# Two of sixteen query groups of an L1 attention move from VectorE to ScalarE, and row scatters are spread over three stages

**Profiler page.** The page is one execution under the profiler, slowest core; times in us unless marked ns, Lnnn a source line. Parts: engine busy times, 40 slices in busy tenths (PEclk is TensorE's granted clock), DMA queues, the critical chain, the costliest instruction groups (busy, mean ns, idle before and its releaser), DMA issues. The chain is left out here.

```text
span 12618.1 us, 140467 instructions
## 1 busy us (share of the span) xinstructions
PE 7456.7 (59%) x55587; PEld 4143.2 (33%) x55587; DVE 6520.1 (52%) x8339; ACT 2988.3 (24%) x5420; POOL 6241.6 (49%) x6469
## 2 busy tenths in 40 slices
PE   5998999999928966977777776555740000000006
PEld 3665666666615633222222222233230000000002
DVE  5788688100008982469999998244441111111123
ACT  2333433333413322322222222122210000000002
POOL 0004777777760002557777777100005777777770
PEclk8998999999968975999999999656755555555557
DMA  4001000101100000000000000100001111111120
GB/s 163 18 18 32 25 30 20 31 20 36 29 8 18 21 8 28 1 1 2 2 2 2 2 2 2 1 0 0 1 1 21 20 20 20 20 20 20 20 43 7
DMA packets 269296, 230.57 MB, mean 18 GB/s; under 512 B 213979, under 2 KB 252171, under 8 KB 262862
## 3 DMA queue, kind: packets, MB, share of 16 engines
q1 hardware_dynamic: 61806, 190.57, 4.5%
q0 software_dynamic: 206880, 31.52, 4.3%
HBM read 161.07 MB, written 60.59 MB: 18 GB/s over the span
## 5 line engine op out<-in xcount | busy, mean ns | idle before, releaser
L2043 POOL DMA_INDIRECT sorted<-by_row_rows,by_row_idx x2112 | 2033.8, 963 | 2045.4 <-SPq L57 1177.5
L2129 POOL DMA_INDIRECT sorted<-r_rows,r_pos x2112 | 2053.4, 972 | 1705.4 <-PE bank L589 1063.1
L2270 POOL DMA_INDIRECT g_g<-table,g_el x2112 | 2012.7, 953 | 643.6 <-issue 643.6
L1755 DVE TENSOR_TENSOR a_top<-bank,a_k 128x2048 f32<-128x2048 f32 x1024 | 2254.2, 2282 | 8.2 <-PE bank L1917 4.2
L2383 PE MATMUL bank<-sc_ident,g_tail 128*20 128x128 f32 x3 | 0.8, 401 | 2698.6 <-PEq L65 2698.6
L1917 PE MATMUL bank<-a_top,sc_pick_row 128*32 128x512 f32 x8192 | 1099.5, 617 | 526.3 <-DVE a_top L1755 502.4
L570 PE MATMUL bank<-f_space,f_proj 128*128 128x512 f32 x2048 | 981.7, 603 | 380.2 <-DVE f_qa L772 377.9
L2301 DVE TENSOR_TENSOR g_a<-g_g,g_flag 128x256 f32<-128x256 f32 x33 | 26.0, 789 | 2152.6 <-DMA g_g<-table,g_el 2152.6
L2118 DVE TENSOR_TENSOR_SCAN r_work<-r_hit,r_base 128x528 f32<-128x528 bf16 x772 | 1017.4, 1318 | 27.6
L589 PE MATMUL bank<-f_space,f_to_y 112*128 112x512 f32 x2048 | 967.0, 600 | 19.7 <-ACT f_space L681 19.7
L2383 PEld LDWEIGHTS bank<-sc_ident,g_tail 128*20 128x20 f32 x3 | 0.3, 107 | 2698.7 <-issue 2698.7
(11 more groups left out here) (481 smaller groups left out, 12239.7 us busy)
## 6 DMA issues: line engine op xcount, KB each, us to landing
f_wm<-folded SPq DMA_DIRECT2D x16, 4608.0 KB
sorted<-r_rows,r_pos POOLq DMA_INDIRECT x2112
sorted<-by_row_rows,by_row_idx POOLq DMA_INDIRECT x2112, 2.1
g_g<-table,g_el POOLq DMA_INDIRECT x2112, 2.6
states<-g_st SPq DMA_DIRECT2D x33, 768.0 KB, 3.4
fp_raw<-t_modes SPq DMA_DIRECT2D x4, 2304.0 KB, 15.4
folded<-fp_turned SPq DMA_DIRECT2D x16, 576.0 KB, 9.2
folded<-fp_crossed SPq DMA_DIRECT2D x16, 576.0 KB, 10.0
```

Source lines behind the costliest of these rows:

```text
L1755: v.tensor_tensor(top[:, n % RD].rearrange("p q (h s) -> p q h s", s=S), q, kk, ALU.max).then_inc(top_done, 1)
L2043: p.indirect_dma_start(out=self.dst, out_offset=bass.IndirectOffsetOnAxis(ap=self.idx[:, k:k + 1], axis=0), in_=self.rows[:, k, :], in_off ...
L2129: p.indirect_dma_start(out=self.dst, out_offset=bass.IndirectOffsetOnAxis(ap=self.pos[:, k // PART_STEPS, at:at + 1], axis=0), in_=self.ro ...
L2270: p.indirect_dma_start(out=g[:, c % GB, j, :], out_offset=None, in_=d["table"], in_offset=bass.IndirectOffsetOnAxis(ap=el[:, at, 0:1], axi ...
```

**Timings so far.**

| | before |
|---|---|
| median of 3 runs, us | 12638.33 (12622.26 to 12638.41) |
| profiled execution: time / span, us | 12619.86 / 12618.1 |
| TensorE (PE) busy, share of the span | 7456.7 us, 59% |
| VectorE (DVE) busy | 6520.1 us, 52% |
| ScalarE (ACT) busy | 2988.3 us, 24% |
| GpSimd (POOL) busy | 6241.6 us, 49% |
| TensorE weight load (PEld) busy | 4143.2 us, 33% |
| VectorE max operations of the L1 attention, L1755 | 2254.2 us, x1024 |

**Reference program.**

```python
def _L1_attn_ref(x, wqv_w, wqv_b, wk, fanin_w, fanin_b):   # x: [128, 64, 64], 8 heads
    ...
    q, vf, vb = (v[:, :, :h], v[:, :, h:2 * h], v[:, :, 2 * h:])
    k = x[:, :, None, :] * wk[None, None]
    a = _l1_scores(q, k)             # -sum_w |q[b,s,h,:] - k[b,t,h,:]| / sqrt(w)
    a = jnp.concatenate([a, jnp.zeros((b, 1, t, h), a.dtype)], axis=1)
    a = jax.nn.softmax(a, axis=1)[:, :t]
    ...                              # two weighted sums, sigmoid gate, dense, residual
```

**Change tried.**

- `ACT_SLOTS = 2`: of the 16 steps of a tile, VectorE makes the first 14. The last 2 are made by ScalarE as relu(q - k) in a buffer `over`, with 8 activations (one for each head, 128x64) for each of 4 queries, 64 in a tile, cut in 8 parts that stand between its other work. As max(q, k) = k + relu(q - k), the constant `minus_image` gets +1 in place of -1 for these queries.
- ScalarE needs the query as a bias in SBUF: `hold` copies those of both slots out of PSUM, one activation per tile, and VectorE waits for it (`qs_ready`) in place of the queries' matmuls (`q_done`).
- TensorE makes the next tile's queries after step 11 in place of 13, and steps 14 and 15 wait for `over_done`.
- The scatters, in the same order of edges, are issued 352 beside `e0`, 25 a tile beside the L1 attention (1600), and the last 160 beside the next experts stage, `e1`, which had none.

```diff
@@ -1151,20 +1151,23 @@
                                              gt_turned, gt_moved, u_done, u_moved, g_spread, gated, y_done, y_moved, o_done, o_used, *_, loaded, sent0, sent1):
 
             if beside is not None:
-                @block.sync
-                def _(sp):
-                    beside.fetch_all(sp, loaded)
+                scatter, first_send, sends = beside
+                if first_send == 0:
+                    @block.sync
+                    def _(sp):
+                        scatter.fetch_all(sp, loaded)
 
                 @block.gpsimd
                 def _(p):
-                    p.wait_ge(loaded, 32)
-                    rounds = FIRST_SENDS // STEP_SENDS
+                    if first_send == 0:
+                        p.wait_ge(loaded, 32)
+                    rounds = sends // STEP_SENDS
                     for n in range(rounds):
                         if n < 2 * GS:
                             p.wait_ge(xt_moved, n // 2 + 1)
                         else:
                             p.wait_ge(y_done, (n - 2 * GS) * GS * units // (rounds - 2 * GS) + 1)
-                        beside.send_some(p, n * STEP_SENDS, STEP_SENDS, (sent0, sent1)[n % 2])
+                        scatter.send_some(p, first_send + n * STEP_SENDS, STEP_SENDS, (sent0, sent1)[n % 2])
                     p.wait_ge(sent0, 16 * STEP_SENDS * (rounds // 2))
                     p.wait_ge(sent1, 16 * STEP_SENDS * (rounds // 2))
 
...
@@ -1647,14 +1650,17 @@
             add_stage(t, h, h, x[:])
 
 
-TILE_SENDS = 28
-FIRST_SENDS = 320
+TILE_SENDS = 25
+FIRST_SENDS = 352
+ACT_SLOTS = 2
 STEP_SENDS = 4
 
 
 def l1_attention(t, wq, wk, wvf, wvb, fan, fan_b, by_row):
 
     nc, NH, Q4, I16, RD, GP = t.nc, 8, 4, 16, 3, 8
+    V16 = I16 - ACT_SLOTS
+    step_of = lambda n: n // V16 * I16 + n % V16
     GROUPS = TILES // GP
     SENDS = 8
     with ExitStack() as ctx:
...
@@ -1671,6 +1677,8 @@
         vf = sb("vf", [P, 2, NH, 2, D])
         vb = sb("vb", [P, 2, 2, 4, D])
         top = sb("top", [P, RD, Q4, NH * S])
+        over = sb("over", [P, ACT_SLOTS, Q4, NH, S])
+        qs = sb("qs", [P, 2, ACT_SLOTS, NH * Q4])
         ex = sb("ex", [P, 512])
         ln = sb("ln", [P, 512])
         a = sb("a", [P, 2, NH, S])
...
@@ l1_attention @@
             @block.gpsimd
             def _(p):
                 for k in range(TILES):
-                    p.wait_ge(top_done, I16 * k + 1)
+                    p.wait_ge(top_done, V16 * k + 1)
                     by_row.send_some(p, FIRST_SENDS + k * TILE_SENDS, TILE_SENDS, sent[k % SENDS])
                 for one in sent:
                     p.wait_ge(one, 16 * TILE_SENDS * TILES // SENDS)
...
@@ -1745,11 +1753,11 @@
                 scaled(0)
                 for k in range(TILES):
                     v.wait_ge(ks_done, k + 1)
-                    v.wait_ge(q_done, k + 1)
-                    for i in range(I16):
-                        n = k * I16 + i
+                    v.wait_ge(qs_ready, k + 1)
+                    for i in range(V16):
+                        n = k * V16 + i
                         if n >= RD:
-                            v.wait_ge(sum_done, n - RD + 1)
+                            v.wait_ge(sum_done, step_of(n - RD) + 1)
                         q = q_b[k % 2][:, :].rearrange("p (h q i) -> p i q h", h=NH, q=Q4)[:, i].unsqueeze(3).broadcast_to([P, Q4, NH, S])
                         kk = ks[:, k % 2].unsqueeze(1).broadcast_to([P, Q4, NH, S])
                         v.tensor_tensor(top[:, n % RD].rearrange("p q (h s) -> p q h s", s=S), q, kk, ALU.max).then_inc(top_done, 1)
...
@@ -1762,7 +1770,7 @@
                             scaled(g + 1)
                         if g >= 1 and r == 1 and i == 4:
                             gated(g - 1)
-                        if g >= 1 and r == 1 and i == 14:
+                        if g >= 1 and r == 1 and i == 13:
                             add(g - 1)
                 gated(GROUPS - 1)
                 add(GROUPS - 1)
...
@@ -1791,6 +1799,24 @@
                         last = act.activation(ks[:, k % 2, e, :], xk[:, k // GP % 2, k % GP, :], ACT.Copy, scale=wk[:, e:e + 1])
                     last.then_inc(ks_done, 1)
 
+                def over_keys(k, part):
+                    slot, q = part // Q4, part % Q4
+                    if part == 0:
+                        act.wait_ge(qs_ready, k + 1)
+                        act.wait_ge(ks_done, k + 1)
+                    if q == 0 and k >= 1:
+                        act.wait_ge(sum_done, I16 * (k - 1) + V16 + slot + 1)
+                    for e in range(NH):
+                        at_q = e * Q4 + q
+                        last = act.activation(over[:, slot, q, e, :], ks[:, k % 2, e, :], ACT.Relu, scale=-1.0, bias=qs[:, k % 2, slot, at_q:at_q + 1])
+                    if q == Q4 - 1:
+                        last.then_inc(over_done, 1)
+
+                def hold(k):
+                    act.wait_ge(q_done, k + 1)
+                    held = q_b[k % 2][:, :].rearrange("p (n i) -> p i n", i=I16)[:, V16:I16, :]
+                    act.activation(qs[:, k % 2], held, ACT.Copy).then_inc(qs_ready, 1)
+
                 def squares(g):
                     act.wait_ge(centred, g + 1)
                     act.activation(sq[:], x[:, :, 0, :], ACT.Square).then_inc(squared, 1)
...
@@ -1851,29 +1877,46 @@
                 turned_in(0, 0)
                 keys(0)
                 turned_in(0, 1)
+                hold(0)
+
+                def over_some(k, lo, hi):
+                    if k < TILES:
+                        for part in range(lo, hi):
+                            over_keys(k, part)
+
                 for k in range(TILES + 1):
                     g, r = k // GP, k % GP
                     if k >= 1:
                         exp1(k - 1)
+                    over_some(k, 0, 1)
+                    if k >= 1:
                         log(k - 1)
+                    over_some(k, 1, 2)
                     if g >= 1 and r == 1:
                         gate(g - 1)
                     if k >= 1:
                         exp2(k - 1)
                     if g + 1 < GROUPS and r == 3:
                         squares(g + 1)
+                    over_some(k, 2, 4)
                     if k < TILES:
                         values(k)
                     if g + 1 < GROUPS and r == 3:
                         root(g + 1)
                     if k >= 1:
                         move(k - 1)
+                    over_some(k, 4, 5)
                     if k < TILES:
                         backs(k)
                     if k + 1 < TILES:
                         keys(k + 1)
+                    over_some(k, 5, 6)
                     if k >= 1:
                         outs(k - 1)
+                    over_some(k, 6, 7)
+                    if k + 1 < TILES:
+                        hold(k + 1)
+                    over_some(k, 7, 8)
                     if g + 1 < GROUPS and 5 <= r < 7:
                         turned_in(g + 1, r - 5)
                 gate(GROUPS - 1)
...
@@ -1897,7 +1940,8 @@
                 def queries(k):
                     pe.wait_ge(xt_moved, k // 4 + 1)
                     if k >= 2:
-                        pe.wait_ge(top_done, I16 * (k - 1))
+                        pe.wait_ge(top_done, V16 * (k - 1))
+                        pe.wait_ge(over_done, ACT_SLOTS * (k - 1))
                     for e in range(NH):
                         for m in range(2):
                             last = pe.matmul(q_b[k % 2][m * D:(m + 1) * D, e * S:(e + 1) * S], wq[:, e * D:(e + 1) * D], own_xt(k, m), start=True, stop=True)
...
@@ -1911,10 +1955,14 @@
                     pe.matmul(sums[k % 2][:, :], xq[:, k // GP % 2, k % GP, :], wsum[:].unsqueeze(2).broadcast_to([D + 1, NH, S]), start=False, stop=False, skip_group_check=True)
 
                 def step(k, i):
-                    n = k * I16 + i
-                    pe.wait_ge(top_done, n + 1)
+                    n = k * V16 + i
+                    if i < V16:
+                        pe.wait_ge(top_done, n + 1)
+                    else:
+                        pe.wait_ge(over_done, ACT_SLOTS * k + i - V16 + 1)
                     for q in range(Q4):
-                        last = pe.matmul(sums[k % 2][32 * q:32 * q + 32, :], t.pick_row[:, i, :], top[:, n % RD, q, :], start=False, stop=(i == I16 - 1), skip_group_check=True)
+                        rhs = top[:, n % RD, q, :] if i < V16 else over[:, i - V16, q].rearrange("p h s -> p (h s)")
+                        last = pe.matmul(sums[k % 2][32 * q:32 * q + 32, :], t.pick_row[:, i, :], rhs, start=False, stop=(i == I16 - 1), skip_group_check=True)
                     last.then_inc(sum_done, 1)
 
                 def den(k):
...
@@ -1985,7 +2033,7 @@
                                 values(k)
                             if i == 8:
                                 backs(k)
-                            if i == 13 and k + 1 < TILES:
```

(14 more changed lines are left out.)

**Forecast.** VectorE was taken to pace the L1 attention stage: 282 us saved by 128 fewer max operations, less 19 us of stalls, gives -263 us, so 12375 us. Range 12345 to 12450 us.

**Outcome.** Faster: a run takes 2.1% less time than it did.

| | before | after |
|---|---|---|
| median, us | 12638.37 (8 runs, 12622.26 to 12644.83) | 12365.21 (8 runs, 12355.45 to 12371.77) |
| ratio after / before | | 0.9785, 95% interval 0.9775 to 0.9796 |
| span of the profiled execution, us | 12618.1 | 12371.9 |

The kernel is 273 us faster (258 to 284 us by the interval).

The account below looks back on a forecast made before the run.

Parts of the forecast that it names:

- The main cause: L1 attention: VectorE sets the pace; 128 fewer max operations at 2.20 us save 282 us, all on the path.
- The second condition: L1 attention: GpSimd's scatters per tile, cut from 28 to 25, need 31.5 us, level with VectorE's new tile.
- What is given back: L1 attention: TensorE's later steps and tiles where ScalarE also does gate or root cost 0.3 us per tile, 19 us.
- the ring of three buffers: L1 attention, between tiles: it lets VectorE run only 6.6 us ahead while two TensorE steps of 1.07 us follow step 13.
- ScalarE's room: L1 attention: 64 Relu activations add 16 us to ScalarE's 10.1 us per tile, 26 of 31.5 us.
- The rival for a slower kernel: L1 attention: ScalarE's in-order chain exceeds the tile, VectorE waits for copied queries; 12675 us in all; chance of slower 0.03.
- The moved scatters: Experts stages: 192 scatters moved out are hidden, 32 more in the first, 160 (202 us) beside the second.

Follow-up runs that it names:

- e0: Not a run: the experts stage ahead of the L1 attention; 590.9 us with 352 scatters beside it, 591.8 us with 320.
- e1: Not a run: the experts stage behind the L1 attention, given the last 160 scatters by the change; 297 to 304 us from trace to trace.

**Why the prediction was right.**

**The main cause.** The kernel is faster because VectorE's max operations pace the L1 attention, and the change takes 2 of 16 away from VectorE in each of 64 tiles. They follow each other almost without a gap, before (5.9 us idle of 2301.2) and after (17.5 of 2032.1). The 128 operations at 2.20 us were forecast to save 282 us on the path; the group's busy time fell from 2254.2 to 1972.8 us, by 281.4, and the stretch from first to last maximum from 2298.9 to 2029.8 us. The kernel came out at 12365 us where 12375 (12345 to 12450) was forecast. The forecast saving was 263 us; the L1 stage's own in the traces is 265.6 us, and the whole kernel's is 273 us, or 262.5 us against a second batch of runs of the kernel before. How near the total came to the forecast is in part luck, as the kernel before alone moved by 10.6 us between the two batches.

**The second condition: GpSimd.** The forecast set 25 issues of 1.26 us (31.5 us) against VectorE's new tile of 31.5 us, and before 28 issues (35.3 us) against 35.9: two engines level, both to be shortened together. That held. With the new spread of scatters alone the kernel took 12628 us against 12628 before, ratio 0.9998, so it saves nothing. With ScalarE's two steps and the old 28 scatters a tile it took 12587 us, 41 us less than before: VectorE was done at 7564 us, and GpSimd's 2264 us of issues held the stage to 7822 us. Only both together give the 273 us. In the changed kernel GpSimd is nearly level still: it issues for 1541.1 + 482.5 = 2023.6 us beside a stretch of 2032.1 us.

```profile
L2091 POOL DMA_INDIRECT sorted<-by_row_rows,by_row_idx x1600 | 1541.1, 963 | 532.7 <-issue 482.5 <-DVE a_top L1763 50.3
```

**What is given back.** Forecast: 0.3 us a tile, 19 us, from the ring of three buffers at the seam between two tiles and from the tiles where ScalarE also has gate or root. Measured: 15.8 us, 12.3 in the stretch of the maxima and 3.5 ahead of it. The size was near and its cause was half right. VectorE's waits in the changed kernel:

```profile
DVE a_y L1742 <- ACT a_sg L1873: 21.8, 8, 13.6
DVE a_top L1763 <- ACT a_qs L1818: 11.5, 4, 6.9
DVE a_top L1763 <- PE bank L1965: 3.1, 3, 1.1
```

Seven waits for the gate's sigmoid, 8.2 us (21.8 less the 13.6 at the very end, where before had 12.7); three for the copied queries, 4.6 us (11.5 less the 6.9 ahead of the first maximum, where before waited 3.8 for the keys); three for TensorE, 3.1 us. No wait recurs at every seam. With 8 of 64 Relu activations a tile left, VectorE's idle time in the stretch fell from 17.5 to 1.7 us. The waits for the gate are ScalarE's load: 8.2 us in each of the three traces with the whole Relu work, none with an eighth of it. The other 7.7 us did not repeat. With the same Relu work and the old scatters they were 1.7 us:

```profile
DVE a_y L1742 <- ACT a_sg L1873: 21.8, 8, 13.6
DVE a_top L1763 <- ACT a_qs L1818: 7.6, 2, 6.9
DVE a_top L1763 <- PE bank L1965: 1.0, 1, 1.0
```

The kernel before, without any Relu, had four waits for TensorE, 4.2 us. So how much of the 7.7 us comes from ScalarE's load is not shown. The ring of three buffers cost nothing at the seam in the run with few Relu activations: TensorE's two extra steps are still there, and VectorE never waited for TensorE.

**ScalarE's room.** Forecast: 64 Relu activations at the 0.25 us of a key copy, 16 us a tile on top of 10.1. Measured: 1021.2 us / 64 = 16.0 us, 25.1 us in all of 31.7. The Trainium skill, "ScalarE: Activation LUTs", section "Table sets: the hidden batching unit", says that cheap functions such as relu stand in every table set; the trace agrees, as each of the five groups of table loads in the L1 stage has the same count after as before (64 for the logarithm, 64 for the second exponential, and 8 each for the gate, the root and the first exponential), 1283 ns each, for 4096 more activations. The same page of the Trainium skill, section "What ACT_TABLE_LOAD costs", gives about 280 ns + 0.833 ns an element for an activation with a pointer bias, with 93 ns of overlap back to back: an estimate of 240 ns for 64 elements, where the trace has 249.

**The rival for a slower kernel.** It was that ScalarE's chain of exponential, Relu parts, logarithm and query copy outgrows the tile and VectorE waits for the copied queries at each seam, at 12675 us. It did not come: ScalarE's 25.1 us fit into the tile, and VectorE waited for the copied queries at three seams of 63. What keeps them off the path is that TensorE makes them early. With them put back behind step 13, VectorE waited for them at 57 of 63 seams, 2.6 us at most of them and 143 us in all, and the kernel took 12504 us. In the changed kernel VectorE's steps 12 and 13 cover queries and copy.

**The moved scatters.** Forecast as hidden, and they are: `e0`, the experts stage ahead, took 590.9 us with 352 and 591.8 with 320. `e1`, the experts stage behind, was 7.0 us longer in the changed kernel's trace, and it would be easy to put that down to the scatters. The runs speak against that: with its scatters it took 304.3, 299.4, 299.3 and 304.0 us in four traces, without them 297.3 and 303.5 us in two. The second part of the stage takes 197.3 us at a mean granted clock of 0.85 and 203.5 us at 0.82, both without scatters, and 199.4 us at 0.84 and 204.3 us at 0.82 with them: the time goes with the clock, and at the clock of 0.82 the whole stage took 303.5 us without scatters and 304.0 and 304.3 with them. Why the clock differs from run to run is open. Two traces without scatters are too few to say that they have no part in it.

**What to carry to other kernels.**

- Before an engine is relieved, add up what the others do per tile in the same stage, with an asynchronous issuer's issue gaps included: here GpSimd's 35.3 us would have left 41 of 273 us. Work that has no deadline in a stage (here scatters that only the graph attention reads) goes where its engine is idle.
- When a group of steps moves to another engine, the last step of the old one comes sooner, and what was placed by step number must move with it: two steps' difference in the place of the queries is worth 139 us.
- A seam is hidden when producer and copy fit in the steps that remain; look at the waits' count (57 of 63 seams, or three) as well as at their sum.

**What was not expected of the hardware.**

- `e1`'s time varies between 297 and 304 us from trace to trace with TensorE's granted clock, with and without GpSimd's DMAs beside it. A difference of 7 us in an untouched matmul stage is no evidence of contention.
- One max operation of 128x2048 read from PSUM took a median of 2281 ns in some runs and 2271 ns in others (both of before's code and of the changed code). It does not lengthen the stage: VectorE's busy time over the maxima was 2295.3 us in the traces of 2281 and of 2271 ns with 1024 of them, and 2014.6 and 2014.4 us with 896, so that they follow each other at the same pitch. Why the durations differ is open.
